# A four-layer attention and FFN kernel on one core: another order of the small work in a step, queries and keys as two products one step earlier, the FFN on the raw residual, value products in groups of 16

## The diff under test

The tables of slots are new. The row maximum's helper `mxp` is padded to 128 columns. The queries and the keys are two products at two slots, and each has a semaphore and a bank of its own; they, the layernorm and the loads of x come one step (turn offset) earlier, and so does the store of the parts, which now have two buffers. The sync queue issues the stacks first in a step. The value product of a turn is made one turn earlier, with four buffers. The first layernorm's normalisation `xn` moves from VectorE to ScalarE (scale and bias), with one more GpSimd operation for the bias. The second layernorm isn't applied ahead of the FFN: `wfT` has its column means taken off once in the setup, the raw `x1` is transposed and multiplied, and the product is scaled with `rstd2` as it is added to the residual, in two pieces. The attention-times-values products of four heads and both key halves, 16 instructions, are issued in one group instead of two groups of 8. The small products have fixed banks.

```diff
-FIRST, LAST = -5, TURNS + 3
+FIRST, LAST = -6, TURNS + 3
...
-SEGMENTS = [(FIRST, 11, False), (6, 20, True), (26, 11, False), (37, 20, True), (57, 11, False)]
+SEGMENTS = [(FIRST, 12, False), (6, 16, True), (22, 15, False), (37, 20, True), (57, 11, False)]
...
-PE_AT = {"z": 0, "xnT": 1, "mrow": 3, "q": 5, "k": 5, "x1nT": 9, "y0": 12, "y1": 12, "v": 13}
-ACT_AT = {"xnT": 3, "o_sb": 3, "mrow": 3, "x1nT": 9, "v": 13}
-DVE_AT = {"var2": 2, "mxp1": 0, "mxp2": 1, "x2": 1, "st1_0": 2, "st1_1": 3, "var1": 4, "x1n_0": 5, "x1n_1": 6,
-          "xn_0": 7, "xn_1": 8, "recip": 10, "x1": 12, "st2_0": 14, "st2_1": 15}
-
-QK_OUT_AT = [{(0, 0): 5, (1, 0): 6, (0, 1): 7, (1, 1): 7, (0, 2): 9, (1, 2): 9},
-             {(0, 0): 6, (1, 0): 7, (0, 1): 8, (1, 1): 9}]
-
-QUADS_AT = {(0, 0): 6, (0, 1): 7, (1, 0): 9, (1, 1): 10, (2, 0): 14, (2, 1): 17, (3, 0): 18, (3, 1): 19}
-POOL_ORDER = ["splits", "rstd2", "rstd1", "norm", "x1b", "xb", "rope"]
-SP_ORDER = ["parts", "rows", "sums", "stacks", "reciprocals"]
+PE_AT = {"x1T": 0, "xnT": 1, "q": 4, "z": 5, "mrow": 8, "k": 9, "y0": 11, "y1": 12, "v": 15}
+ACT_AT = {"x1T": 0, "xnT": 1, "o_sb": 3, "mrow": 8, "xn_0": 12, "xn_1": 14, "v": 15}
+DVE_AT = {"mxp1": 0, "mxp2": 1, "st1_0": 2, "st1_1": 3, "var1": 4, "x2_0": 5, "x2_1": 6, "recip": 10, "x1": 12,
+          "st2_0": 13, "st2_1": 14, "var2": 15}
+
+QK_OUT_AT = [{(0, 0): 4, (0, 1): 5, (0, 2): 6, (1, 0): 9, (1, 1): 10, (1, 2): 11},
+             {(0, 0): 4, (0, 1): 6, (1, 0): 9, (1, 1): 11}]
+
+QUADS_AT = {0: 6, 1: 10, 2: 14, 3: 18}
+POOL_ORDER = ["rstd2", "x1b", "splits", "rstd1", "norm", "xb", "rope"]
+SP_ORDER = ["stacks", "sums", "parts", "rows", "reciprocals"]
...
-        mxp = sb("mxp", [128, TT, 2, H], BF16)
+        mxp = sb("mxp", [128, TT, 128], BF16)
...
-        vpad = sb("vpad", [128, 2, TT, 2, 8, 32])
+        vpad = sb("vpad", [128, 4, TT, 2, 8, 32])
...
-        part = sb("part", [128, 2, PARTS, T], BF16)
+        part = sb("part", [128, 2, 2, PARTS, T], BF16)
...
-        SMALL = {"z": (-4, x2_ok), "xnT": (4, xnT_ok), "mrow": (1, mrow_ok), "qk": (4, qk_ok),
-                 "x1nT": (-3, x1nT_ok), "y": (-2, x1_ok), "v": (1, v_ok)}
-        ORDER = sorted(SMALL, key=lambda name: PE_AT[{"qk": "q", "y": "y0"}.get(name, name)])
-        def small(n, name):
-            return ps_small[:, (n.c + ORDER.index(name)) % 2]
+        SMALL = {"x1T": (-3, x1T_ok, 0), "q": (5, q_ok, 0), "mrow": (1, mrow_ok, 0), "y": (-2, x1_ok, 0),
+                 "xnT": (5, xnT_ok, 1), "z": (-3, x2_ok, 1), "k": (5, k_ok, 1), "v": (2, v_ok, 1)}
+        ORDER = [[name for name in SMALL if SMALL[name][2] == bank] for bank in range(2)]
+        def small(name):
+            return ps_small[:, SMALL[name][2]]
         def small_bank_free(eng, n, name):
-            for at in range(ORDER.index(name) - 2, -3 * len(ORDER), -2):
-                off, reader = SMALL[ORDER[at % len(ORDER)]]
-                off += at // len(ORDER)
+            order = ORDER[SMALL[name][2]]
+            for at in range(order.index(name) - 1, -3 * len(order), -1):
+                off, reader, _ = SMALL[order[at % len(order)]]
+                off += at // len(order)
                 if n.has(off):
                     return reach(eng, reader, n, 1, off + 1)
...
-                if job == "parts" and n.has(3):
-
-                    reach_all(sp, n, (parts_ok, 1, 4, 0), (stacks_in, STACKS, 3, 0))
-                    sp.dma_start(parts_dram[n.ring(3, 2)].rearrange("w s p t -> p (w s) t"),
-                                 part[:, :, :, :].rearrange("p w s t -> p (w s) t")).then_inc(parts_out, 16)
+                if job == "parts" and n.has(4):
+
+                    reach_all(sp, n, (parts_ok, 1, 5, 0), (stacks_in, STACKS, 3, 0))
...
                               (parts_out, 16, 4, 0),
+                              (stacks_in, STACKS, 3, 0),
                               (st_ps, 16, 0, 0))
...
+                    reach(pool, rstd1_ok, n, 1, 7)
+                    nc.gpsimd.tensor_tensor(mr1[:, :], nm1[:, :], rstd1[:, :], ALU.mult).then_inc(mr1_ok, 1)
...
+                        if h == ACT_AT[f"xn_{i}"] and n.has(6):
+                            if i == 0:
+                                reach(act, mr1_ok, n, 1, 7)
+                                reach(act, xnT_ps, n, 1, 6)
+                            last = nc.scalar.activation(xn[:, i], xa[:, (n.c + 6) // 2 % 2, n.c % 2, i],
+                                                        ACT.Identity, scale=rstd1[:, i:i + 1], bias=mr1[:, i:i + 1])
+                            if i == 1:
+                                last.then_inc(xn_ok, 1)
+                    if h == ACT_AT["x1T"] and n.has(-3):
...
+                if off == 6:
+                    reach(dve, xn_ok, n, 1, 6)
+                    nc.vector.tensor_scalar(nm1[:, :], mv[:, :, 0], -1.0, None, ALU.mult)
...
-                        if h == DVE_AT[f"x1n_{i}"] and n.has(-3):
-
-                            if i == 0:
-                                reach(dve, rstd2_ok, n, 1, -2)
-                                reach(dve, x1nT_ps, n, 1, -3)
-                            last = nc.vector.tensor_scalar(x1n[:, i], x1[:, i], mv2[:, i, 0:1], rstd2[:, i:i + 1],
-                                                           ALU.subtract, ALU.mult)
-                            if i == 1:
-                                last.then_inc(x1n_ok, 1)
...
-                        if h == DVE_AT[f"xn_{i}"] and n.has(5):
-
-                            if i == 0:
-                                reach(dve, rstd1_ok, n, 1, 6)
-                                reach(dve, xnT_ps, n, 1, 5)
-                            last = nc.vector.tensor_scalar(xn[:, i], xa_now[:, i], mv1[:, i, 0:1], rstd1[:, i:i + 1],
-                                                           ALU.subtract, ALU.mult)
-                            if i == 1:
-                                last.then_inc(xn_ok, 1)
...
-                    if h == DVE_AT["x2"] and n.has(-4):
-                        reach(dve, x1b_ok, n, 1, -3)
-                        reach(dve, z_ps, n, 1, -3)
-                        if n.c % 2 == 0:
-                            reach(dve, x2_out, n, 8, -6)
-                        nc.vector.tensor_tensor(x2[:, (n.c - 4) // 2 % 2, n.c % 2], tiles(small(n, "z")),
-                                                x1b[:, :, :], ALU.add).then_inc(x2_ok, 1)
+                    for i in range(TT):
+                        if h == DVE_AT[f"x2_{i}"] and n.has(-3):
+                            if i == 0:
+                                reach(dve, rstd2_ok, n, 1, -2)
+                                reach(dve, x1b_ok, n, 1, -2)
+                                reach(dve, z_ps, n, 1, -2)
+                                if n.c % 2:
+                                    reach(dve, x2_out, n, 8, -5)
+                            last = nc.vector.scalar_tensor_tensor(
+                                x2[:, (n.c - 3) // 2 % 2, (n.c - 3) % 2, i], tiles(small("z"))[:, i],
+                                rstd2[:, i:i + 1], x1b[:, i], ALU.mult, ALU.add)
+                            if i == 1:
+                                last.then_inc(x2_ok, 1)
             steps(dve, step)
...
+                mm(ps_pv[:, 1, 0:128], averages[:, :], wfT, start=True, stop=True).then_inc(setup_pe, 1)
...
+                nc.vector.tensor_tensor(wfT, wfT, ps_pv[:, 1, 0:128], ALU.subtract).then_inc(setup_dve, 1)
...
-            def times_v(n, off, u, s):
+            def times_v(n, off, u):
 
                 i, r = u % 2, u // 2
-                if s == 0:
-                    reach(pe, exp_ok, n, 16, off, 4 * u + 4)
-                    if u == 0:
-                        reach(pe, v_ok, n, 1, off + 1)
-                        reach(pe, o_ok, n, 1, off)
-                for j in range(4):
-                    last = mm(ps_pv[32 * j:32 * j + 32, r], vpad[:, n.ring(off, 2), s, i, r * 4 + j, :],
-                              pt[:, u, j, s], start=(i == 0 and s == 0), stop=(i == 1 and s == 1))
-                if s == 1:
-                    last.then_inc(pv_ps, 1)
+                reach(pe, exp_ok, n, 16, off, 4 * u + 4)
+                if u == 0:
+                    reach(pe, v_ok, n, 1, off + 1)
+                    reach(pe, o_ok, n, 1, off)
+                for s in range(TT):
+                    for j in range(4):
+                        last = mm(ps_pv[32 * j:32 * j + 32, r], vpad[:, n.ring(off, 4), s, i, r * 4 + j, :],
+                                  pt[:, u, j, s], start=(i == 0 and s == 0), stop=(i == 1 and s == 1))
+                last.then_inc(pv_ps, 1)
...
-                if name == "qk":
+                if name == "q":
+                    reach(pe, xnT_ok, n, 1, 6)
+                    last = mm(bank[:, 0:T], wqT[a], xnT[:, n.ring(5, 4)], start=True, stop=True)
+                    done = q_ps
+                if name == "k":
```

(84 more changed lines are left out.)

121 lines of the change are left out of this document (61 added, 60 removed).

## The program it belongs to

```python
def _layernorm(x, eps=1e-05):
    return (x - mean(x, -1)) / sqrt(var(x, -1) + eps)

def attn_a(x):                       # x: (32, 256, 128)
    q, k = rope(x @ Wq.T + bq), rope(x @ Wk.T + bk)      # 16 heads of 8
    v = x @ Wv.T + bv
    attn = softmax(q @ k.T / sqrt(8), axis=-1)           # (32, 16, 256, 256)
    return (attn @ v) @ Wo.T + bo

def attn_b(x):                       # as attn_a, without rope,
    ...                              # each product times a scalar s

def ffn(x):
    lilora = up_aux @ (lora_up @ (lora_down @ down_aux))
    return x @ W.T + b + x @ lilora.T

x = x + attn_a(_layernorm(x))
x = x + ffn(_layernorm(x))
x = x + attn_b(_layernorm(x))
x = x + ffn(_layernorm(x))
```

## The kernel as it stood

| what | before |
|---|---|
| time, median of 3 runs (lowest to highest) | 1192.06 us (1186.48 to 1192.37) |
| the profiled execution: its own time; its span | 1188.72 us; 1186.9 us |
| mean granted TensorE clock | 0.981 of full speed |
| TensorE (PE) busy | 1093.3 us, 92% |
| VectorE (DVE) busy | 1018.6 us, 86% |
| ScalarE (ACT) busy | 833.4 us, 70% |
| GpSimd (POOL) busy | 640.3 us, 54% |
| DMA engines, mean over the 16 | 43.9% |
| chain of waits that ended last, by engine | PE 47%, DVE 20%, DMA 13%, issue 8%, sync queue 7% |
| the same chain, some of its lines | ks from parts_dram 11%, mx (L543) 10%, x1n (L563) 6%, xn (L580) 3% |
| PE busy in the first fortieth of the span (30 us) | 2 tenths |

### Profiler output for the unedited kernel

The page is one execution under the profiler, slowest core; times in us unless marked ns, Lnnn a source line. Parts: engine busy times, 40 slices in busy tenths (PEclk is TensorE's granted clock), DMA queues, the critical chain, the costliest instruction groups (busy, mean ns, idle before and its releaser), DMA issues.

```text
span 1186.9 us, 30549 instructions
## 1 busy us (share of the span) xinstructions
PE 1093.3 (92%) x9866; PEld 625.7 (53%) x9866; DVE 1018.6 (86%) x2248; ACT 833.4 (70%) x1729; POOL 640.3 (54%) x654
## 2 busy tenths in 40 slices
PE   2699999999999999999999999999999999999894
PEld 1255555555555555555555555555555555555453
DVE  2777898898999999989999999999999999998642
ACT  2266777777787777777777777777777777777571
POOL 6456767767776776776434533443453344344222
PEclk9998999999999999999999999999999999999886
DMA  3434444454454445444444444444454444444311
GB/s 115 123 100 121 137 133 127 134 138 120 129 146 132 128 130 142 124 131 138 139 131 137 139 126 126 133 139 128 129 140 122 128 135 136 129 131 136 96 37 39
DMA packets 141696, 148.55 MB, mean 125 GB/s; under 512 B 23474, under 2 KB 123954, under 8 KB 132274
## 3 DMA queue, kind: packets, MB, share of 16 engines
q1 hardware_dynamic: 141626, 147.65, 43.9%
HBM read 110.92 MB, written 34.60 MB: 123 GB/s over the span
## 4 chain that ended last, share of the span: by engine, by line
PE 47%; DVE 20%; DMA 13%; issue 8%; SPq 7%; POOL 2%; ACT 2%; DVEq 1%; ACTq 0%; POOLq 0%
PE ps_mx L655 12%; PE ps_st L644 11%; PE ps_pv L668 11%; DMA ks<-parts_dram 11%; DVE mx L543 10%; DVE x1n L563 6%; PE ps_small L700 4%; PE ps_small L715 3%; DVE xn L580 3%; SPq L329 2%; PE ps_small L729 1%; SPq L314 1%; PE ps_small L721 1%; SPq L325 1%; PE ps_small L686 1%
## 5 line engine op out<-in xcount | busy, mean ns | idle before, releaser
L543 DVE TENSOR_REDUCE mx<-ps_mx 128x2 f32<-128x512 f32 x1024 | 689.1, 684 | 113.9 <-PE ps_mx L655 104.0
L445 ACT ACTIVATE pt<-ps_st 128x512 f32<-128x512 f32 x1024 | 591.6, 598 | 268.8 <-PE ps_st L644 260.2
L655 PE MATMUL ps_mx<-ks,qs 72*128 72x256 bf16 x2048 | 405.3, 280 | 50.6 <-DMA ks<-parts_dram 27.8
L644 PE MATMUL ps_st<-qs,ks 74*128 74x256 bf16 x2048 | 399.8, 277 | 0.1
L668 PE MATMUL ps_pv<-pt,vpad 128*32 128x256 f32 x4096 | 330.4, 395 | 0.2
L644 PEld LDWEIGHTS ps_st<-qs,ks 74*128 74x128 bf16 x2048 | 158.4, 98 | 229.4 <-ACT pt L445 162.7
L655 PEld LDWEIGHTS ps_mx<-ks,qs 72*128 72x128 bf16 x2048 | 182.8, 99 | 135.8 <-DVE mx L543 75.3
L361 POOL TENSOR_TENSOR rstd<-ve,half_neg 128x2 f32<-128x2 f32 x64 | 44.9, 701 | 295.0 <-DVE ve L523 294.9
L668 PEld LDWEIGHTS ps_pv<-pt,vpad 128*32 128x32 f32 x4096 | 81.2, 108 | 109.2 <-issue 100.8
L563 DVE TENSOR_SCALAR x1n<-x,mv,rstd 128x128 f32<-128x128 f32 x128 | 122.2, 958 | 4.1 <-POOL rstd L361 4.1
L376 POOL TENSOR_TENSOR rstd<-ve,half_neg 128x2 f32<-128x2 f32 x64 | 44.3, 692 | 120.2 <-DVE ve L523 114.8
(11 more groups left out here) (58 smaller groups left out, 1002.5 us busy)
## 6 DMA issues: line engine op xcount, KB each, us to landing
qs<-parts_dram SPq DMA_DIRECT2D x64, 576.0 KB
ks<-parts_dram SPq DMA_DIRECT2D x192, 192.0 KB
parts_dram<-part SPq DMA_DIRECT2D x64, 384.0 KB, 4.8
rb<-rsum_dram SPq DMA_DIRECT2D x128, 128.0 KB
xa<-in_x SPq DMA_DIRECT2D x16, 256.0 KB, 2.8
xr<-in_x SPq DMA_DIRECT2D x16, 256.0 KB, 2.9
mid<-x SPq DMA_DIRECT2D x16, 256.0 KB, 2.3
xa<-mid SPq DMA_DIRECT2D x16, 256.0 KB, 3.0
```

Source lines behind the costliest of these rows:

```text
L445: nc.scalar.activation(pt[:, u, h % 4], ps_st[:, ST_BANK[h]], ACT.Exp, scale=float(D) ** -0.5).then_inc(exp_ok, 1)
L543: nc.vector.tensor_reduce(mx[:, n.ring(2, 2), :, h], ps_mx[:, h % 2], AX, ALU.max, negate=True).then_inc(mx_ok, 1)
L644: last = mm(ps_st[:, ST_BANK[h], s], ks[0:KALL, r, h, s * 128:s * 128 + 128], qs[0:KALL, r, h, :], start=True, stop=True)
L655: last = mm(ps_mx[:, h % 2, i], qs[0:KMAX, r, h, i * 128:i * 128 + 128], ks[0:KMAX, r, h, :], start=True, stop=True)
```

## Timing with the edit

Change in run time: -4.2%.

The kernel after the change takes 1144.56 us (median of 4 runs, 1131.18 to 1153.75); the kernel before takes 1191.39 us (median of 4 as well, 1186.48 to 1192.37). The ratio is 0.958, with a 95% interval of 0.949 to 0.967: 4.2% faster. One of the four runs after, 1153.75 us, 2.0% above the fastest, is left out of the ratio. The profiled execution took 1131.18 us, with a span of 1129.4 us and a granted clock of 0.976, against 0.981 before.

The account below looks back on a forecast made before the run. TensorE and VectorE, both nearly full, were taken to bound 64 steps of about 17.4 us. Saving 1.2 us a step (0.57 switches, 0.65 idle) gave 1192 - 77 + 5 = 1120 us, 8 in 10 between 1082 and 1165 us.

Parts of the forecast that it names:

- VectorE's load: VectorE in each step: without the two normalisations (3.4 us), its load falls from 15.7 to about 12.7 us, no longer a second limit.
- The switches of TensorE: TensorE's value products: four groups less a step save 0.14 us of switch each, 0.57 us a step.
- The failed step: TensorE's open idle time, 4.2% or 0.7 us a step: about 0.65 us a step of it was to go.
- The stacks' wait vanishes: Stack loads, a DMA share of 11% of the chain of waits: issued early in a step, their wait should vanish.
- The filling step of 5 us: Pipeline filling: one more filling step was to cost about 5 us.
- The way to a slower kernel: Groups of 16 hold TensorE over 1 us, Exp and row-maximum streams run dry: 1234 us; slower by over 0.5%, chance 0.08.

Follow-up runs that it names:

- run 413: Not a follow-up run but a verb and a count: TensorE had run 413 instructions in the first 100 us of the kernel after, against 394 before.

## Afterwards

### Why the prediction was right, and which of its terms were not

1120 us was forecast, 1082 to 1165 us as the range, and 1144.56 us came: faster, as forecast, by 47 us instead of 72.

**The main cause of the outcome.** The change takes work off both engines that were nearly full, TensorE (92% busy) and VectorE (86%), and the shorter step can only be had because the sync queue now issues the big loads, 1,152 KB of stacks, at the very start of a step. Groups: value products in groups of 16 alone, put into the kernel before, took it from 1197.13 to 1177.25 us, ratio 0.981; that is TensorE's part and some of VectorE's, whose busy time fell by 52 us in that run. VectorE's part: two thirds of the load that was taken away, put back into the kernel after as operations whose results nobody reads, brought it from 0.958 to 0.975. The queue's part: with the row sums issued ahead of the stacks and nothing else changed, the kernel after took 1204.00 us, ratio 1.014 (1.003 by its two shorter runs), so the whole gain was gone. The parts don't add up as separate sums. All three put back gave 0.993.

**VectorE's load, right in kind.** The forecast was that it falls from 15.7 to 12.7 us a step. It fell by 150 us over 64 steps, 2.3 us a step. The two normalisations were 197 us; what replaced them cost more than forecast: the negation of the means 405 ns instead of something tiny, and the FFN's sum 2 x 338 ns for 416 ns. Part of the 197 us was not the operations' own time: with the groups of 16 alone in the kernel before, the second normalisation took 551 ns on average instead of 958.

**The switches of TensorE, right in the row, too large in the sum.** 0.14 us saved for each pair of groups was forecast, and the trace after shows 1.01 us for one group of 16 against 2 x 0.57 us. As time this was to be 36 us. Groups of 16 alone on the kernel before gave 20 us, and groups of 8 put back alone on the kernel after cost 12 us, within the error of the runs. That part of a saved switch is spent waiting for the other engines is a reading, not shown by itself; and the 20 us also hold the shorter normalisations of that run.

**The failed step: 0.65 us a step out of TensorE's idle time.** The step said that with VectorE relieved TensorE would wait less; it was more than half of the 1.2 us a step in the sum. Its idle share between 200 and 1080 us was 4.2% before and is 5.9% after, 0.25 us a step more instead of 0.65 less. VectorE's relief is real, but TensorE's idle time isn't bought back; other waits took the place. The mean step went from 17.3 to 16.5 us, 0.8 us where 1.2 were forecast, and by these records all of that is shorter holding, not less waiting: TensorE's busy time fell by 69 us, 49 us of them in the value products. Busy time holds some waiting, since the ends of matmuls are modelled, so this split is rough.

**A term that the forecast didn't have: the clock.** Between 200 and 1080 us the kernel before never ran below full clock; the kernel after ran at 1.2 GHz for some 29 us. Each of these stretches came with a wait of TensorE of 1.65 to 2.97 us, behind a VectorE that stood waiting for the row sums, and in one of them a group of 16 took 1.94 us instead of 1.07. The estimate from these figures is at most 15 us of the 25 that are missing between 1120 and 1145 us. It fits that with VectorE's extra operations and groups of 8 both put back the clock never fell there, but no run changed the clock alone.

**The stacks' wait vanishes, right, and with a cost that was not foreseen.** The stacks are the 1,152 KB of query and key parts loaded in each step. Their 11% of the chain went to 1%. In its place VectorE stands still for 76.5 us for the row sums, two loads of 8 KB a step, which now travel behind the stacks: 16% of the chain. That is where the gap between 1120 and 1145 us would be looked for. But no run got it back. The reciprocal three slots later took 1175.15 us, since the sync queue's last jobs and the next stacks stand behind it; the row sums on ScalarE's queue left the wait at 81 us and took 1161.37 us; the row sums ahead of the stacks removed the wait and cost 4.7 to 5.8%, since then the row maxima (mrow) travel behind the stacks and TensorE waits for them. In each order tried something small travelled behind the 1,152 KB, and of the places tried a VectorE with slack waited for it most cheaply. Whether smaller stacks would free the rest was not tried.

**The filling step of 5 us did not show.** TensorE had run 413 instructions in the first 100 us, against 394 before: with one step more in the pipeline the start was not later.

**The way to a slower kernel, by starving behind groups of 16, did not come.** ScalarE does wait behind them (0.81 and 0.78 us ahead of single Exps in the timeline after, behind the groups at 806.10 and 810.16 us), but the kernel before with such groups is faster, not slower.

### What to carry to other kernels

Where a kernel moves about a megabyte a step through the same DMA engines as its small, urgent transfers, draw the loop of the queue first: which small transfer travels behind the big one, and which engine waits for it. The order of two jobs in the queue was worth 4.7 to 5.8% here, more than putting back either engine's load cost, and shifting the consumer or changing the issuing queue didn't help. When an engine's load is taken away, count what ends its waits afterwards: here the idle share of the fullest engine rose from 4.2% to 5.9%, and with it came stretches at half clock. An experiment that is meant for one engine can relieve another: look at every engine's busy time before a gain is put down to one of them.

### What the runs showed of the hardware

**A VectorE operation on float32 in SBUF can last as long as the GpSimd operation beside it.** The same 128x128 operation took 1036 ns (x1n) and 643 ns (xn) on average in the stretch 300 to 1100 us of the kernel before. Its timeline gives both ends of it: beside a GpSimd operation it ends 0.09 us after that one, alone it takes 0.33 us.

```profile
799.11 1.26 DVE L580 TENSOR_SCALAR xn<-xa,mv,rstd 128x128 f32<-128x128 f32 x1
799.12 1.16 POOL L369 TENSOR_TENSOR part<-qk,part 128x512 bf16<-128x512 f32 x1 [1.48 <-ACT part L430]
...
815.47 0.33 DVE L580 TENSOR_SCALAR xn<-xa,mv,rstd 128x128 f32<-128x128 f32 x1
```

The four operations a step of the same kind that were added to the kernel after have a median of 332 ns and a longest of 1252 ns, and one that began at 796.66 us ended at 797.49, 0.08 us after the GpSimd operation of 796.15 to 797.41:

```profile
796.15 1.26 POOL L395 TENSOR_TENSOR ctxn<-o_sb,rb 128x512 f32<-128x512 f32 x1
796.66 0.83 DVE L595 TENSOR_SCALAR spare<-x,pack_first 128x128 f32<-128x128 f32 x1
...
798.28 0.33 DVE L595 TENSOR_SCALAR spare<-x,pack_first 128x128 f32<-128x128 f32 x1
```

The row maxima, which read PSUM, have a mean of 683 to 686 ns in all the runs. The Trainium skill, page "SBUF — State Buffer", section "SBUF: two separate sides", says of the port pair that VectorE and GpSimd share that it is an exclusive lock: whichever of a GpSimd operation and a VectorE operation that needs the pair starts first holds it for its whole instruction, and the other blocks. The ends in the rows above agree with that; the first pair of starts lies 0.01 us apart, so it doesn't tell which of the two took the ports. So part of what the two normalisations cost VectorE before reads as waiting for its neighbour: four like operations a step put back at other times in the step took 452 ns on average, 115 us in all, where the normalisations had taken 197 us, and with the value products in groups of 16 the second normalisation, unchanged and at its old slots, went from 958 to 551 ns.

**A transfer of 8 KB behind 1,152 KB is late from either queue.** Issued by the sync queue the row sums cost VectorE 76.5 us of waiting, issued by ScalarE's queue 81.1 us; issued ahead of the stacks they cost 5.4 us. The Trainium skill, page "DMA: Bandwidth & Descriptors", section "Issuing engines are not separate DMA queues", says that all issuing engines' transfers run on the same 16 DMA engines. The first two waits agree with that.

**TensorE's clock fell behind waits of about 2 us.** Between 200 and 1080 us the granted clock was 1.00 throughout in the kernel before, and in the kernel after it fell to 0.50 (1.2 GHz) six times, each time behind or within a wait of TensorE of 1.65 to 2.97 us. The same group of 16 value instructions took 1.07 us at the full clock and 1.94 us at 0.50.
